# A sampling stage with a third buffer of each kind and with the first corners taken one tile ahead

**Trace summary.** One profiled execution on the slowest core, in us unless ns is written; L12 is line 12 of the kernel. 1 busy time (PEld: TensorE's weight loads), 2 busy tenths in 40 slices (PEclk: granted clock), 3 DMA queues, 4 the chain that ended last, 5 costly groups with the idle time before them and its releaser, 6 DMA issues. The chain is left out here.

```text
span 3185.9 us, 52704 instructions
## 1 busy us (share of the span) xinstructions
PE 2384.7 (75%) x16558; PEld 1676.6 (53%) x16559; DVE 1970.2 (62%) x4879; ACT 1260.9 (40%) x2915; POOL 1000.5 (31%) x922
## 2 busy tenths in 40 slices
PE   4636666666676717599999999988975675889686
PEld 3525545554454515377777777755663343555353
DVE  7776666675676779566666666666563344444355
ACT  2324334443343433355555555543323331445122
POOL 2066665666666544000000000015003444000564
PEclk8857777887788855699999999998787778999888
DMA  7677777777777602433344344432003333554232
GB/s 236 194 233 236 237 249 231 231 252 241 254 230 243 208 4 69 74 88 85 86 83 91 72 87 83 88 80 77 0 1 99 86 80 95 129 132 120 82 89 73
DMA packets 282579, 424.39 MB, mean 133 GB/s; under 512 B 111351, under 2 KB 203448, under 8 KB 282490
## 3 DMA queue, kind: packets, MB, share of 16 engines
q0 software_dynamic: 58368, 251.71, 24.4%
q1 hardware_dynamic: 224138, 171.78, 22.1%
HBM read 332.22 MB, written 69.54 MB: 126 GB/s over the span
## 5 line engine op out<-in xcount | busy, mean ns | idle before, releaser
L528 DVE SCALAR_TENSOR_TENSOR dfm_samp<-dfm_gath,dfm_wt,dfm_samp 128x192 f32<-128x192 f32 x1728 | 613.3, 414 | 313.7 <-ACT dfm_samp L550 263.9
L503 POOL DMA_INDIRECT dfm_gath<-corner_table,dfm_idx x576 | 595.6, 1034 | 486.4 <-DVE dfm_samp L528 185.3
L625 PE MATMUL dfm_y<-dfm_wconv,dfm_sampT 128*128 128x192 f32 (+1 forms) x1792 | 428.5, 383 | 104.0 <-issue 83.1
L1165 DVE TENSOR_TENSOR ffn_hf<-ffn_hf,ffn_coef 128x512 f32<-128x512 f32 x387 | 267.5, 691 | 298.8 <-ACT ffn_hf L1129 272.9
L625 PEld LDWEIGHTS dfm_y<-dfm_wconv,dfm_sampT 128*128 128x128 f32 (+1 forms) x1792 | 349.7, 225 | 142.5 <-issue 116.6
L1106 PE MATMUL ffn_out<-w_dh,ffn_hh 128*128 128x192 f16 x1536 | 378.8, 247 | 7.2 <-DVE ffn_hl L1169 4.0
L1129 ACT ACTIVATE ffn_hf<-ffn_up 128x512 f32<-128x512 f32 x387 | 231.1, 597 | 376.4 <-PE ffn_up L1085 376.4
L1106 PE MATMUL ffn_out<-w_dh,ffn_hl 128*128 128x192 f16 x1536 | 378.2, 246 | 0.0
L1106 PE MATMUL ffn_out<-w_dl,ffn_hh 128*128 128x192 f16 x1536 | 378.1, 246 | 0.0
L613 PE MATMUL dfm_t<-all_ident,dfm_samp 128*128 128x128 f32 (+1 forms) x896 | 171.1, 318 | 247.4 <-DVE dfm_samp L528 177.1
L558 ACT ACTIVATE dfm_sampT<-dfm_t 128x512 f32<-128x512 f32 (+1 forms) x256 | 128.5, 520 | 561.6 <-remote 329.0
(11 more groups left out here) (432 smaller groups left out, 5200.2 us busy)
## 6 DMA issues: line engine op xcount, KB each, us to landing
ffn_coef<-comb_by_expert SPq DMA_DIRECT2D x272, 256.0 KB, 5.7
corner_table<-all_y SPq DMA_DIRECT2D x32, 768.0 KB, 6.9
slot_out<-moe_y SPq DMA_DIRECT2D x39, 384.0 KB, 2.9
dfm_gath<-corner_table,dfm_idx POOLq DMA_INDIRECT x576
all_x<-in_x SPq DMA_DIRECT2D x8, 768.0 KB, 8.0
token_rows<-moe_ring SPq DMA_DIRECT2D x16, 384.0 KB
out<-all_x SPq DMA_DIRECT2D x16, 384.0 KB
route_piece<-in_w SPq DMA_DIRECT2D x10, 384.0 KB
```

The costliest lines, as they stand in the source:

```text
L503: nc.gpsimd.indirect_dma_start(out=gath[:, t % 2, n, :], out_offset=None, in_=table, in_offset=bass.IndirectOffsetOnAxis(ap=idx[:, t, n:n ...
L528: last = nc.vector.scalar_tensor_tensor(out=s, in0=gath[:, u, n, c * C:(c + 1) * C], scalar=wt[:, u, n, c:c + 1], in1=s, op0=ALU.mult, op1 ...
L625: last = nc.tensor.matmul(ps_y[u][:, 0:C], sampT[0:rows(m), u, m * P:(m + 1) * P], wconv[0:rows(m), m, :], start=(m == 0), stop=(m == CONV ...
L1165: v.tensor_tensor(hf[:, n % HB], hf[:, n % HB], c, ALU.mult).then_inc(s_hf, 1)
```

**Old kernel.**

| | before |
|---|---|
| time, median of 3 (lowest to highest) | 2873.89 us (2869.93 to 2875.24) |
| profiled execution, span | 3185.9 us |
| busy in the span: TensorE, VectorE, ScalarE, GpSimd | 75%, 62%, 40%, 31% |
| first accumulation of the sampling stage starts | 188.5 us |
| last accumulation of the sampling stage starts | 1114.3 us |
| HBM read and written, mean over the span | 126 GB/s |

**Task.**

```python
g = jax.vmap(lambda im, yy, xx: im[:, yy, xx])(x, yc, xc)
return g * (wt * valid)[:, None]
...
p = corner(y0i, x0i, (1.0 - wy1) * (1.0 - wx1) * mask) + corner(y0i, x0i + 1, (1.0 - wy1) * wx1 * mask) + corner(y0i + 1, x0i, wy1 * (1.0 - wx1) * mask) + corner(y0i + 1, x0i + 1, wy1 * wx1 * mask)
out = jnp.einsum('bckhw,ock->bohw', p, w.reshape(co, c_, K))
...
mean = y.mean(axis=(0, 2, 3))
var = y.var(axis=(0, 2, 3))
yn = (y - mean[None, :, None, None]) * jax.lax.rsqrt(var + 1e-05)[None, :, None, None]
yn = yn * gamma[None, :, None, None] + beta[None, :, None, None]
return jax.nn.gelu(yn, approximate=False)
...
x = x + _L0_conv_ref(_ln_c(x), ...)
```

**Change tried.** The gathered, sampled, turned, squared and result tiles have three buffers each. The third gathered, sampled and turned buffers, and all squared ones, lie in the space of X. The batch norm reloads X from the input in eight pieces, and its three rows of parameters are loaded in the sampling stage. ScalarE does the first corners of tile t + 1 in its step for tile t, between the copies of the turned tiles t - 1 and t. The loops go three tiles at a time, with the last tile outside of them; the steps of TensorE keep their order. The core of the diff:

```diff
+def stage_deform(nc, io, om, bias, grid, scratch, table, X, Y, ones, ident, sums, par):
...
-        gath = k.sb("gath", [P, 2, K9, 4 * C])
-        samp = k.sb("samp", [P, 2, CONV_K])
-        sampT = k.sb("sampT", [P, 2, CONV_M * P])
+        BUF = 3
+        spare = X[:].rearrange("p t c -> p (t c)")
+        n_g, n_s, n_t = K9 * 4 * C, CONV_K, CONV_M * P
+        n_y = n_g + n_s + n_t
+        gath = [k.sb(f"gath{i}", [P, K9, 4 * C]) for i in range(BUF - 1)]
+        gath.append(spare[:, 0:n_g].rearrange("p (n c) -> p n c", n=K9))
+        samp = [k.sb(f"samp{i}", [P, CONV_K]) for i in range(BUF - 1)] + [spare[:, n_g:n_g + n_s]]
+        sampT = [k.sb(f"sampT{i}", [P, CONV_M * P]) for i in range(BUF - 1)] + [spare[:, n_g + n_s:n_g + n_s + n_t]]
...
-        wt = k.sb("wt", [P, 2, K9, 4])
...
-        ysq = k.sb("ysq", [P, 2, 2, C])
+        ysq = spare[:, n_y:n_y + BUF * 2 * C].rearrange("p (u a c) -> p u a c", u=BUF, a=2)
...
+        ps_y = [k.ps(f"y{i}") for i in range(BUF)]
...
+        s_w, s_par = k.sem("weights_loaded"), k.sem("batchnorm_rows_loaded")
+        s_g = [[k.sem(f"gathered{u}_{n}") for n in range(K9)] for u in range(BUF)]
...
+            for n, name in enumerate(("gamma", "beta", "conv_b")):
+                sp.dma_start(par[:, n, :], io[name].to_broadcast([P, C])).then_inc(s_par, 16)
+            sp.wait_ge(s_par, 48)
...
-                    if n % GROUP == 0 and t > 1:
-                        pool.wait_ge(s_acc, (t - 2) * PER + GROUP * (n + GROUP))
+                    if n % GROUP == 0 and t >= BUF:
+                        pool.wait_ge(s_acc, (t - BUF) * PER + GROUP * (n + GROUP))
...
-                        out=gath[:, t % 2, n, :], out_offset=None, in_=table,
-                        in_offset=bass.IndirectOffsetOnAxis(ap=idx[:, t, n:n + 1], axis=0)).then_inc(s_g[t % 2][n], 16)
+                        out=gath[t % BUF][:, n, :], out_offset=None, in_=table,
+                        in_offset=bass.IndirectOffsetOnAxis(ap=idx[:, t, n:n + 1], axis=0)).then_inc(s_g[t % BUF][n], 16)
...
...
+                    if g0 == 0:
+                        nc.vector.tensor_copy(wt[:, (u + 2) % BUF], wts[:, at((t + 2) % T)]).then_inc(s_wt, 1)
+            with dve.Fori(0, T // BUF) as i:
+                for u in range(BUF):
+                    tile(BUF * i + u, u)
+            tile(T - 1, 0)
...
                 if group == 0:
-                    if not isinstance(t, int) or t > 1:
-                        act.wait_ge(s_turn, (t - 1) * BANKS)
+                    if not isinstance(t, int) or t >= BUF:
+                        act.wait_ge(s_turn, (t - 2) * BANKS)
                     act.wait_ge(s_wt, t + 1)
                 for n in range(group * GROUP, (group + 1) * GROUP):
                     act.wait_ge(s_g[u][n], 16 * (q + 1))
-                    nc.scalar.activation(samp[:, u, n * C:(n + 1) * C], gath[:, u, n, 0:C], ACT.Copy,
+                    nc.scalar.activation(samp[u][:, n * C:(n + 1) * C], gath[u][:, n, 0:C], ACT.Copy,
                                          scale=wt[:, u, n, 0:1]).then_inc(s_first, 1)
...
-            def tile(t, u, q, turned=True, kept=True):
-                first_corners(t, u, q, 0)
+            def step(t, u, q, turned=True, kept=True, ahead=True):
+                before, after = (u - 1) % BUF, (u + 1) % BUF
+                if ahead:
+                    first_corners(t + 1, after, q, 0)
                 if turned:
-                    copy_turned(t - 1, 1 - u, (1,))
-                first_corners(t, u, q, 1)
+                    copy_turned(t - 1, before, (1,))
+                if ahead:
+                    first_corners(t + 1, after, q, 1)
                 if turned:
-                    copy_turned(t - 1, 1 - u, (2, 3))
-                first_corners(t, u, q, 2)
-                if kept:
-                    act.wait_ge(s_conv, t - 1)
+                    copy_turned(t - 1, before, (2, 3))
+                if ahead:
+                    first_corners(t + 1, after, q, 2)
+                if not isinstance(t, int) or t >= BUF:
+                    act.wait_ge(s_conv, t - 2)
                 copy_turned(t, u, (0,))
                 if kept:
-                    keep_y(t - 2, u)
-            for t in range(2):
-                tile(t, t, 0, t > 0, False)
-            with act.Fori(1, T // 2) as i:
-                for u in range(2):
-                    tile(2 * i + u, u, i)
-            copy_turned(T - 1, 1, (1, 2, 3))
-            keep_y(T - 2, 0)
-            keep_y(T - 1, 1)
+                    keep_y(t - 2, after)
+            for group in range(K9 // GROUP):
+                first_corners(0, 0, 0, group)
+            for t in range(BUF):
+                step(t, t, (t + 1) // BUF, t > 0, t > 1)
+            with act.Fori(1, T // BUF) as i:
+                for u in range(BUF):
+                    step(BUF * i + u, u, i + (u + 1) // BUF)
+            step(T - 1, 0, 0, ahead=False)
+            copy_turned(T - 1, 0, (1, 2, 3))
+            keep_y(T - 2, 2)
+            keep_y(T - 1, 0)
...
-                    conv(t - 2, u, 2)
+                    conv(t - 2, older, 2)
                 turn(t, u, (1,))
                 if sampled > 0:
-                    conv(t - 1, 1 - u, 0)
+                    conv(t - 1, before, 0)
                 if summed:
-                    add_sums(t - 3, 1 - u)
+                    add_sums(t - 3, u)
...
+        s_ch, s_var, s_sd = k.sem("dve_chain"), k.sem("variance_ready"), k.sem("std_ready")
         s_mul, s_z, s_gelu, s_add = k.sem("scaled"), k.sem("normalised"), k.sem("gelu_done"), k.sem("added")
         s_aff = k.sem("scale_shift_ready")
         block = ctx.enter_context(nc.Block())
         GRP = 8
+        s_x = [k.sem(f"input_reloaded{g}") for g in range(T // GRP)]
         @block.sync
         def _(sp):
-            for n, name in enumerate(("gamma", "beta", "conv_b")):
-                sp.dma_start(par[:, n, :], io[name].to_broadcast([P, C])).then_inc(s_in, 16)
+            for g, sem in enumerate(s_x):
+                sp.dma_start(X[:, g * GRP:(g + 1) * GRP, :],
+                             io["x"][g * GRP * P:(g + 1) * GRP * P].rearrange("(t p) c -> p t c", p=P)).then_inc(sem, 16)
         @block.vector
         def _(dve):
...
@@ -708,6 +728,7 @@
             def add_back(g):
                 dve.wait_ge(s_gelu, g + 1)
+                dve.wait_ge(s_x[g], 16)
                 x = X[:, at(g * GRP, GRP), :]
...
         ident, ones = k.sb("ident", [P, P]), k.sb("ones", [P, P])
         setup_constants(nc, ident, ones)
```

More of the change, by code:

```diff
@@ L454, in rows_and_weights @@
         ch.link(last)
-def stage_deform(nc, io, om, bias, grid, scratch, table, Y, ones, ident, sums):
+def stage_deform(nc, io, om, bias, grid, scratch, table, X, Y, ones, ident, sums, par):
     with ExitStack() as ctx:
         k = Kit(nc, ctx, "dfm")
-        gath = k.sb("gath", [P, 2, K9, 4 * C])
-        samp = k.sb("samp", [P, 2, CONV_K])
-        sampT = k.sb("sampT", [P, 2, CONV_M * P])
+        BUF = 3
[6 more added lines that the diff above has]
+        sampT = [k.sb(f"sampT{i}", [P, CONV_M * P]) for i in range(BUF - 1)] + [spare[:, n_g + n_s:n_g + n_s + n_t]]
         wconv = k.sb("wconv", [P, CONV_M, C])
@@ L468, in stage_deform @@
         corners = Corners(k, om, bias, grid, scratch, wts, idx)
-        wt = k.sb("wt", [P, 2, K9, 4])
+        wt = k.sb("wt", [P, BUF, K9, 4])
         GROUP, PER = 3, 3 * K9
-        ysq = k.sb("ysq", [P, 2, 2, C])
+        ysq = spare[:, n_y:n_y + BUF * 2 * C].rearrange("p (u a c) -> p u a c", u=BUF, a=2)
         ps_t = [k.ps(f"t{i}") for i in range(4)]
-        ps_y = [k.ps(f"y{i}") for i in range(2)]
+        ps_y = [k.ps(f"y{i}") for i in range(BUF)]
         ps_s = k.ps("s")
-        s_w = k.sem("weights_loaded")
-        s_g = [[k.sem(f"gathered{u}_{n}") for n in range(K9)] for u in range(2)]
+        s_w, s_par = k.sem("weights_loaded"), k.sem("batchnorm_rows_loaded")
+        s_g = [[k.sem(f"gathered{u}_{n}") for n in range(K9)] for u in range(BUF)]
         s_first = k.sem("first_corner")
@@ L512, in _ @@
                 corners.rows_and_weights(dve, ch, part)
-            nc.vector.tensor_copy(wt[:, 0], wts[:, 0]).then_inc(s_wt, 1)
-            with dve.Fori(0, T // 2) as i:
-                for u in range(2):
[L517 to L535, removed]
@@ new lines, in _, with tile @@
+            for t in range(BUF - 1):
+                nc.vector.tensor_copy(wt[:, t], wts[:, t]).then_inc(s_wt, 1)
+            def tile(t, u):
+                n_acc = t * PER
+                for g0 in range(0, K9, 3):
+                    dve.wait_ge(s_first, t * K9 + g0 + 3)
+                    if g0 == 0:
+                        dve.wait_ge(s_wt, t + 1)
+                    for c in range(1, 4):
+                        if c > 1:
+                            dve.wait_ge(s_acc, n_acc)
+                        for n in range(g0, g0 + 3):
+                            s = samp[u][:, n * C:(n + 1) * C]
```

(62 more changed lines are left out.)

**After the run.** Run time went down by 0.5%.

The changed kernel took 2865.22 us (median of 20 runs, 2840.05 to 2986.8) against 2876.92 us for the kernel before (median of 20, 2851.31 to 2894.16). The ratio is 0.995, 95% interval [0.9929, 0.9971]: faster by 0.5%, about 14 us, between 8 and 20. Forecast were 2780 us and a gain of 94 us. The ratio goes by the 15 of the 20 runs after the change that lie within 1.5% of the fastest; with all 20 the medians are 11.7 us apart.

What follows compares the result with a forecast made beforehand. The prediction took gather supply to bound the sampling stage once a third buffer removed most waits. It summed 2874 - 90 (sampling) - 4 (batch norm) = 2780 us, 8 times in 10 between 2735 and 2840 us.

Steps and rivals of the forecast that it cites:

- Two buffers run dry in turn, and a third takes most of both waits away: Sampling stage, about 927 us: VectorE waits 313.7 us, GpSimd 185.3; a third buffer removes most, leaving about 825, 100 less.
- The profiled execution is 11% longer than the timed ones, so of 100 us of gain 90 are counted: Sampling stage: the 100 us gain expected in the profiled execution was counted as 90 us for the timed ones.
- the 825 forecast for the changed kernel: Expected length of the sampling stage after the change, about 825 us, 100 less than in the profiled execution.
- What bounds the stage then is supply, 770 to 829 us, with 825 taken: Sampling stage: supplying the 576 gathers, by GpSimd's issue or the DMA, would be the limit; about 825 us expected.
- The sum of 1.34 us a gather (770 us): GpSimd in the sampling stage: 1.034 us average issue plus 0.30 between, for 576 gathers: 770 us.
- the 1.44: GpSimd's us per gather while VectorE is busy: 1.14 plus 0.30 between, for 576 gathers 829 us.
- The 795 us by the DMA's 285 GB/s: Sampling stage: the gathers' 226 MB moved at 285 GB/s would take 795 us.
- TensorE lighter than VectorE: Sampling stage: VectorE needs 613 us plus small gaps; ScalarE and TensorE were called lighter still.
- The batch norm starts 4 us sooner, and the reload of the input costs nothing: Batch norm no longer waits for its three parameter rows, 4 us less; the input's reload in eight pieces counted as nothing.
- The rival: ScalarE waits for gathers ahead of its copies and so holds TensorE, 2935 us: Sampling stage: late gathers hold ScalarE, then TensorE, 1 us a tile, about 2935 us; given little, slower overall 0.07.

**Why the prediction was wrong.**

The main cause of the measured outcome: the sampling stage was paced by GpSimd's issue of its 576 gathers before the change and still is. In a second profile of the kernel before, as long as its timed runs, GpSimd issued them in 795.9 us from the first to the last, and the changed kernel took 786.6 us; at 1.063 us of work and 0.30 us between, 576 of them take 785 us. A third buffer can't shorten that.

- **Two buffers run dry in turn, and a third takes most of both waits away.** This is the step that failed. It was read from the trace of before: VectorE idle for 313.7 us, GpSimd waiting 185.3 us for VectorE, the DMA changing between 285 and 167 GB/s. But that trace was of an execution of 3185.9 us, where timed runs of the same kernel took 2851 to 2894. In a second profile of the unchanged kernel, 2879.2 us long, GpSimd's waits for VectorE were 35.5 us, all but one of them the 0.3 us that stand between any two issues, and the first-to-last time of the gathers was 145 us less. With the changed kernel held to two tiles ahead the gathers took 794.7 us in place of 786.6: the third gathered buffer is worth 8 us.

  The waits were misread in that execution too. VectorE's were not for gathers: ScalarE, which does the first corners and copies TensorE's transposes in one order, never stood ahead of a first corner in the stage but once at its start (25.1 us, for VectorE's weights). It stood ahead of the copies, before which the kernel has it wait for the transposes. TensorE in turn had 153 us of idle time ahead of its matmuls, in 190 pieces, for which the trace names no cause ("issue" in the lines); in the second profile it had none. In the stretch that was read as a buffer run dry, TensorE came to its matmuls one or a few at a time while GpSimd's gathers went on, and then ScalarE, VectorE and, last, GpSimd waited one for the other. What held TensorE the trace doesn't show. From the waits and the timeline of the first profile (L558 is the copy of the transposes, L550 the first corners, L528 the accumulations):

```profile
ACT dfm_sampT L558 <- remote: 329.0, 54, 15.7
PE dfm_y L625 <- issue: 83.1, 89, 5.1
PE dfm_t L613 <- issue: 64.0, 93, 4.6
```

```profile
719.74 1.90 PE L625 MATMUL dfm_y<-dfm_wconv,dfm_sampT 128*128 128x192 f32 x3 [0.86 <-issue]
...
724.76 0.45 PE L613 MATMUL dfm_t<-all_ident,dfm_samp 128*128 128x128 f32 x1 [1.07 <-issue]
...
727.56 0.60 ACT L558 ACTIVATE dfm_sampT<-dfm_t 128x512 f32<-128x512 f32 x1 [13.30 <-remote]
...
731.17 6.52 DVE L528 SCALAR_TENSOR_TENSOR dfm_samp<-dfm_gath,dfm_wt,dfm_samp 128x192 f32<-128x192 f32 x18 [12.36 <-ACT dfm_samp L550]
...
734.74 0.95 POOL L503 DMA_INDIRECT dfm_gath<-corner_table,dfm_idx  x1 [7.26 <-DVE dfm_samp L528]
```

- **The profiled execution is 11% longer than the timed ones, so of 100 us of gain 90 are counted.** The scaling was the second half of the same failure. The excess wasn't spread over the execution: 145, 100 and 44 us of 307 lay in the three stages in which GpSimd issues indirect DMAs, and hardly any in the rest. From the first accumulation to the end of the last the stage took 926 us in the first profile and 774.5 in the second, already below the 825 forecast for the changed kernel, which took 765.1. So no gain was left by that sum. Two of the three stages have nothing to do with the change.
- **What bounds the stage then is supply, 770 to 829 us, with 825 taken.** Right in kind, and that GpSimd's issue bounds it was measured: with half the bytes a gather the stage kept its length (784.0 us), with a third of VectorE's accumulations it fell to 734.6 us as the issue fell from 1.063 to 0.973 us. The sum of 1.34 us a gather (770 us) was nearer than the 1.44 that the number was taken from. The 795 us by the DMA's 285 GB/s was no bound: with less of VectorE's work it moved 309 GB/s. The forecast also had TensorE lighter than VectorE, where the window that it went by has 602.56 and 602.61 us of work in 915: nothing hung on it here. What was missed is that the timed kernel before already stood at the bound of GpSimd's issue.
- **The batch norm starts 4 us sooner, and the reload of the input costs nothing.** Right: from the copy of the sums to the first instruction 5.5 us before, 0.8 after, so 4.7 us. It is the second largest piece of the gain. From that instruction to the first of the routing stage behind it took 67.3 us both before and after, so the reload cost nothing.
- **The rival: ScalarE waits for gathers ahead of its copies and so holds TensorE, 2935 us.** A wait of TensorE for ScalarE is there, and it costs little. From VectorE's last accumulation to the copy of the sums it took 16.0 us in place of 11.6; with ScalarE's order put back alone it was 12.7 us. On the way the gathers kept their pace (786.6 us with the new order, 787.7 with the old), so nothing else came of it.

The three pieces by the traces, second profile of before against the one after, are a gap of 9.9 us gone ahead of the third tile, 4.7 us at the batch norm, and 4.4 us given back at the end. They make about 10 us. The batch norm's first long instruction starts at 975.62 us in place of 986.76, 11.1 us earlier (1.4 us of it because the first gather started earlier). The timed runs say 14 us, between 8 and 20. What the remaining few us are is not settled, as stages that the change doesn't touch differ by more between executions: from the start of the routing stage to the first scatter of the dispatch it took 1235.5 us before, 1225.7 after, and 1246.2 with ScalarE's order put back alone.

Why the first execution was so long was not found. Shown is where: in the stages in which GpSimd issues gathers or scatters, in the sampling stage with idle time of TensorE that has no named cause, ahead of the waits of the others. In the dispatch too TensorE had such idle time, 61.2 us in 74 pieces ahead of one line's matmuls, and none there in the second profile. Whether a third buffer would help such an execution was not tried: no profile of another one was kept. One of the changed kernel's 20 timed runs took 2986.8 us, at a mean granted clock of 0.792 (0.835 in the first profile of before, 0.867 in the profile after), so long executions didn't end with the change.

**What to carry to other kernels.**

Lay the profiled span beside the timed runs first; where they differ, compare the stages against each other and take a second profile before any wait in it is counted as a gain, since the excess can lie in the very stage that a change is aimed at. Follow a wait back to the engine that waited for nobody before calling it a want of buffers. Before adding buffers, divide the stage's length by the number of its gathers: where that is the issuing engine's time for one (here 1.36 us), only fewer gathers, or a faster issue, make it shorter, and a buffer takes away at most the gaps at the start.

**What the runs showed of the hardware.**

- The time GpSimd takes for a gather's issue depends on VectorE. It was mostly 0.95 us at the start of the stage, while VectorE computed indices and weights, and beside accumulations of 128x192 f32 mostly 1.07 to 1.14 us, at times still 0.95. With a third of the accumulations the mean fell from 1.063 to 0.973 us, and the whole kernel took 46 us less by the medians. The Trainium skill, "SBUF — State Buffer", section "SBUF: two separate sides", states that GpSimd can't write a DMA's descriptors while VectorE runs an operation in a 2-port mode, which locks the port pair that the two share. The measurements agree in direction only: the delay was at most some 0.19 us an issue, where an accumulation took 0.41 us. No run shows whether an accumulation uses such a mode, or that it is this port.
- A busy DMA is no bound in itself. With whole rows its share was 0.87 at 288 GB/s, with half rows 0.50 at 144 GB/s, both at one gather every 1.36 us. The Trainium skill, "Perfetto Trace Analysis", section "What "DMA-bound" means", tells the DMA engines apart from the issuing engine, whose slices are descriptor generation; the half rows agree with the second.
- The order of ScalarE's work changed TensorE's clock. Between 200 and 900 us the granted clock was 0.92 before the change, 0.93 with third buffers alone, and 0.83 with the first corners one tile ahead. In the latter TensorE stood up to 3.9 us at a time waiting for ScalarE's last copy of a tile (between 200 and 940 us 166 us in 57 such waits), and ten matmuls right after such a wait took 3.57 us, where ten others took 1.79: 1.2 in place of 2.4 GHz. The rows, from the waits and the timeline after the change:

```profile
PE dfm_y L644 <- ACT dfm_sampT L573: 110.3, 38, 3.9
PE dfm_y L644 <- ACT all_x L573: 55.9, 19, 3.7
```

```profile
934.79 3.57 PE L644 MATMUL dfm_y<-dfm_wconv,dfm_sampT 128*128 128x192 f32 x10 [3.25 <-ACT dfm_sampT L573]
...
940.60 1.79 PE L644 MATMUL dfm_y<-dfm_wconv,dfm_sampT 128*128 128x192 f32 x10
```

TensorE was busy 524.23 us of those 700 in place of 476.22, and the stage was no longer for it, as TensorE is not its limit.
